# Projection pieces moved between steps, attention normalised in two halves, unread products left out

**Profiler page.** The page is one execution under the profiler, slowest core; times in us unless marked ns, Lnnn a source line. Parts: engine busy times, 40 slices in busy tenths (PEclk is TensorE's granted clock), DMA queues, the critical chain, the costliest instruction groups (busy, mean ns, idle before and its releaser), DMA issues.

```text
span 1162.1 us, 17967 instructions
## 1 busy us (share of the span) xinstructions
PE 1041.7 (90%) x7026; PEld 356.1 (31%) x7026; DVE 588.2 (51%) x948; ACT 862.3 (74%) x947; POOL 320.6 (28%) x359
## 2 busy tenths in 40 slices
PE   3298989999999999999999999999998999878866
PEld 2031223323333233323332333323331233214413
DVE  5040116555647365754655564736575364545373
ACT  2279888888888888888888888888888888880110
POOL 3670061233214131415123321414141002400320
PEclk8599999999999999999999999999999999988676
DMA  4946024722545233803472254523260045000400
GB/s 143 220 125 153 9 83 98 151 31 71 119 71 116 72 80 65 159 7 90 101 147 35 72 119 71 115 73 72 66 101 16 7 101 79 5 14 14 58 16 12
DMA packets 68876, 91.65 MB, mean 79 GB/s; under 512 B 9664, under 2 KB 49648, under 8 KB 68784
## 3 DMA queue, kind: packets, MB, share of 16 engines
q1 hardware_dynamic: 64608, 85.25, 33.3%
q0 software_dynamic: 2480, 4.12, 1.8%
q10 hardware_dynamic: 1696, 1.06, 0.4%
HBM read 50.74 MB, written 18.62 MB: 60 GB/s over the span
## 4 chain that ended last, share of the span: by engine, by line
PE 56%; ACT 17%; issue 14%; DVE 6%; DMA 3%; POOL 2%; ACTq 1%; SPq 0%; POOLq 0%; DVEq 0%
PE psum L861 55%; ACT probs L775 14%; DVE vs L1428 1%; DMA vs<-v_c 1%; ACT L832 1%; POOL xm L609 1%; ACT L775 1%; ACTq L299 1%; POOL vs L632 1%; POOL vs L623 1%; DMA q_stack<-q_stacked 1%; PE psum L951 1%; ACT xm L832 0%; ACT xm L829 0%; PE psum L882 0%
## 5 line engine op out<-in xcount | busy, mean ns | idle before, releaser
L775 ACT ACTIVATE probs<-psum 128x1024 f32<-128x1024 f32 (+1 forms) x832 | 798.5, 1022 | 184.8 <-PE psum L861 182.2
L861 PE MATMUL psum<-probs,v_aug 128*9 128x512 f32 (+1 forms) x3328 | 425.9, 603 | 1.3 <-DVE o_raw L1352 1.2
L861 PE MATMUL psum<-q_stack,k_stack 64*128 64x512 bf16 (+1 forms) x1750 | 323.6, 392 | 58.6 <-ACT probs L775 44.6
L861 PEld LDWEIGHTS psum<-q_stack,k_stack 64*128 64x128 bf16 (+1 forms) x1750 | 84.2, 95 | 476.9 <-ACT probs L775 384.4
L1435 DVE TENSOR_TENSOR_SCAN vs<-w_c,vs 128x514 f32<-128x514 f32 x64 | 102.6, 1602 | 21.6 <-POOL vs L623 17.0
L632 POOL TENSOR_TENSOR vs<-r_c,vs 128x512 f32<-128x512 f32 x64 | 86.5, 1361 | 95.5 <-DVE tmp L1412 53.9
L609 POOL TENSOR_TENSOR xm<-tmp,xa 128x512 f32<-128x512 f32 x40 | 45.5, 1156 | 226.4 <-DVE tmp L1404 226.4
L861 PEld LDWEIGHTS psum<-probs,v_aug 128*9 128x9 f32 (+1 forms) x3328 | 58.4, 89 | 149.3 <-issue 141.3
L1352 DVE COPY o_raw<-psum 128x512 f32<-128x512 f32 x32 | 22.1, 691 | 111.6 <-PE psum L861 111.6
L596 POOL TENSOR_TENSOR rstd<-moments,eps 128x2 f32<-128x2 f32 x24 | 4.7, 197 | 237.8 <-DVE moments L1370 237.8
L1404 DVE SCALAR_TENSOR_TENSOR tmp<-psum,chan,sx 128x256 f32<-128x256 f32 x80 | 33.7, 478 | 59.7 <-PE psum L861 58.8
(11 more groups left out here) (181 smaller groups left out, 1023.9 us busy)
## 6 DMA issues: line engine op xcount, KB each, us to landing
vs<-v_c SPq DMA_DIRECT2D x61, 257.0 KB, 7.3
ctx_t<-in_mask SPq DMA_DIRECT2D x8, 1601.0 KB, 6.6
k_stacked<-k_parts SPq DMA_DIRECT2D x48, 200.1 KB
ctx_t<-in_ctx_t SPq DMA_DIRECT2D x24, 400.0 KB, 6.3
k_stack<-k_stacked SPq DMA_DIRECT2D x31, 300.2 KB, 6.4
q_stack<-q_stacked SPq DMA_DIRECT2D x31, 192.0 KB, 6.8
q_stacked<-q_parts SPq DMA_DIRECT2D x88, 64.0 KB, 3.3
ctx_t<-in_ctx_t SPq DMA_DIRECT2D x8, 401.0 KB, 6.4
```

Of the source, the lines that this page charges most:

```text
L775: nc.scalar.activation(probs[turn_step % NP][t][0:w, :, :], ps[t][0:w, :, :], ACT.Exp).then_inc(exped.sem, 1)
L861: return nc.tensor.matmul(dst, lhsT, rhs, start=start, stop=stop)
```

**Starting point.**

- median of 3 runs: 1161.53 us
- the profiled execution: 1163.91 us
- its span in the trace: 1162.1 us
- TensorE matmul busy: 1041.7 us (90%)
- ScalarE busy: 862.3 us (74%)
- VectorE busy: 588.2 us (51%)
- GpSimd busy: 320.6 us (28%)
- granted TensorE clock, mean: 0.949

**Computes.**

```python
q = hidden_state @ Wq + bq                 # 32 heads of 8
k = encoder_hidden_state @ Wk + bk         # 8 heads of 8
v = encoder_hidden_state @ Wv + bv
scores = jnp.einsum('bkgld,bksd->bkgls', q, k) * scale + mask
attn = jax.nn.softmax(scores, axis=-1)
out = jnp.einsum('bkgls,bksd->bkgld', attn, v) # -> (b, l, 256)
x = out @ Wo + bo + hidden_state
x = (x - mu) * jax.lax.rsqrt(var + EPS) * gamma + beta
```

```python
xa = _ln(x, ln1_w, ln1_b)
sx = concat([first, xa[:, :-1]]) - xa                       # token shift
xxx = tanh((xa + sx * maa_x) @ maa_w1)                      # five parts of 32
xk, xw, xv, xr, xg = xa + sx * (maa_stack + xxx @ maa_w2)
w = exp(-exp(time_decay + tanh(xw @ td_w1) @ td_w2))
r, k, v, g = xr @ Wr.T, xk @ Wk.T, xv @ Wv.T, silu(xg @ Wg.T)
# over the tokens: out = r (u k v + s); s = k v + w s  (8 x 8 state per head)
og = groupnorm_per_head(out) * gn_w + gn_b
x1 = x + og * g @ Wo.T
xc = _ln(x1, ln2_w, ln2_b)
rr = sigmoid(xr2 @ Wfr.T); kk = square(relu(xk2 @ Wfk.T))
return x1 + rr * (kk @ Wfv.T)
```

**Change tried.**

- Piece 3 of the key and value projection of element f moves from step 42 to step 40, behind piece 2; its bias on VectorE moves ahead of the reciprocal of the group norm's deviation.
- The query projection of element f, is no longer whole in step 46 and in bank 7 but half in step 42 and half in step 46, in bank 5; its waits change with that, and VectorE reads bank 5. (Turning `xn` in step 48 then waits for the bias of all pieces instead of the scaled queries.)
- Step 42 joins `LIGHT`.
- `norm_attn` takes the reciprocal and the product for the first 128 queries and then for the other 128, with a signal after each, and step 4 multiplies each half with `w_o` as it comes.
- `keep_going` and its table are gone.

```diff
--- before.py
+++ after.py
@@ -49,16 +49,13 @@
 
 
 DIVIDED = (NC + 1, 3 * NC + 1)
-LIGHT = (2, 4, 8, 10, 12, 20, 24, 26, 28, 38, 48, 50)
-
+LIGHT = (2, 4, 8, 10, 12, 20, 24, 26, 28, 38, 42, 48, 50)
 
 KV_FIRST = (0, 1, 2, 3)
 KV_SECOND = (5, 6, 5, 6)
 KV_BANK = (5, 5, 6, 7)
-KV_STEP = [30, 32, 40, 42]
+KV_STEP = [30, 32, 40, 40]
 A_ROUND, B_ROUND = 33, 10
-
-FILLERS = {4: 12, 10: 24, 12: 7, 16: 6, 36: 2, 38: 3, 44: 13, 48: 11, 50: 8}
 LAST_SPREAD = ((0, 2, 4, 6, 7), (1, 3, 5))
 FIRST_KEYS = 32
 ATTN_STEP = (16, 30, 42)
@@ -245,7 +242,7 @@
         scored, exped, weighed = sig("scored", TILES), sig("exped", TILES), sig("weighed", STEPS)
         o_kept, attn_in = sig("o_kept", GROUPS), sig("attn_in", 64 * GROUPS)
         den_seen = sig("den_seen")
-        den_in, den_turned, attn_normed, wo_done = sig("den_in", 16 * GROUPS), sig("den_turned"), sig("attn_normed"), sig("wo_done", 2)
+        den_in, den_turned, attn_normed, wo_done = sig("den_in", 16 * GROUPS), sig("den_turned", LC), sig("attn_normed", LC), sig("wo_done", 2)
         xb_ready, x0_ready = sig("xb_ready"), sig("x0_ready")
         var_ready, eps_added, rstd_ready = sig("var_ready", 3), sig("eps_added", 3), sig("rstd_ready", 3)
         xn_ready, xt_turned, xa_ready, mix_ready = sig("xn_ready"), sig("xt_turned"), sig("xa_ready"), sig("mix_ready")
@@ -867,9 +864,9 @@
                     last = mm(bank(to)[:, 0:w], w_kv[:, e, :], ctx_t[:, e, at:at + w], e == 0, e == EC - 1)
                 last.then_inc(kv_proj.sem, 1)
 
-            def project_q(a, to):
+            def project_q(a, to, parts=range(EC)):
                 pe.wait_ge(xt_in.sem, xt_in.at(a))
-                for m in range(EC):
+                for m in parts:
                     for e in range(EC):
                         last = mm(halves(to)[:, m, :], w_q[:, e, P * m:P * m + P], x_t[:, e, :], e == 0, e == EC - 1)
                     last.then_inc(q_proj.sem, 1)
@@ -1018,15 +1015,8 @@
                         last = mm(halves(W_BANK[b is None])[:, m, :], td2[:, P * m:P * m + P], td_h[:, :])
                     last.then_inc(td2_done.sem, 1)
 
-            def keep_going(n):
-
-                for _ in range(n):
-                    mm(bank(0), k_stack[0][0:HALF, 0, 0:P], q_stack[0][0:HALF, 0, 0:2, :])
-
             def side(step, it, lo, general):
                 f, a, b, c, d = elements(it, lo)
-                if b is None and c is not None:
-                    keep_going(FILLERS.get(step, 0))
                 if d is not None and step == 0:
                     pe.wait_ge(xk2_ready.sem, xk2_ready.at(d))
                     product(wsq["Wfk"], xk2, 7, kk_done)
@@ -1035,8 +1025,9 @@
                         if c == lo and not general:
                             pe.wait_ge(late_in.sem, ALL_LATE)
                             pe.wait_ge(prepared.sem, 1)
-                        pe.wait_ge(attn_normed.sem, attn_normed.at(c))
-                        product_rows(attn_t, w_o, 5, wo_done)
+                        for lc in range(LC):
+                            pe.wait_ge(attn_normed.sem, attn_normed.at(c, lc + 1))
+                            product_rows(attn_t, w_o, 5, wo_done, (lc,))
                     elif step == 10:
                         pe.wait_ge(xn_ready.sem, xn_ready.at(c))
                         turn_rows(xn, 5, xt_turned)
@@ -1100,7 +1091,7 @@
                     elif step == 48:
                         pe.wait_ge(xn2_ready.sem, xn2_ready.at(c))
                         if f is not None:
-                            pe.wait_ge(q_scaled.sem, q_scaled.at(f))
+                            pe.wait_ge(kv_biased.sem, kv_biased.at(f))
                         turn_rows(xn, 7, xt2_turned)
                     elif step == 50:
                         pe.wait_ge(xr2_ready.sem, xr2_ready.at(c))
@@ -1183,9 +1174,14 @@
                         else:
                             pe.wait_ge(sub_reduced[0].sem, sub_reduced[0].at(a))
                         project_kv(f, n, KV_BANK[n])
-                    if step == 46:
-                        pe.wait_ge(kv_biased.sem, kv_biased.at(f))
-                        project_q(f, 7)
+                    if step == 42:
+                        if c is not None:
+                            pe.wait_ge(std_ready.sem, std_ready.at(c))
+                        else:
+                            pe.wait_ge(kv_biased.sem, kv_biased.at(f, 2))
+                        project_q(f, 5, (0,))
+                    elif step == 46:
+                        project_q(f, 5, (1,))
 
             def first_projection(a, general):
                 for n in range(NK):
@@ -1354,11 +1350,14 @@
             def norm_attn(b):
 
                 dve.wait_ge(den_in.sem, den_in.at(b))
-                nc.vector.reciprocal(den_t[:, :, :], den_t[:, :, :]).then_inc(den_turned.sem, 1)
-                dve.wait_ge(den_turned.sem, den_turned.at(b))
-                dve.wait_ge(attn_in.sem, attn_in.at(b))
-                nc.vector.tensor_tensor(attn_t[:, :, :], attn_t[:, :, :], den_t[:, :, :], ALU.mult)\
-                  .then_inc(attn_normed.sem, 1)
+                for lc in range(LC):
+                    part = slice(P * lc, P * lc + P)
+                    nc.vector.reciprocal(den_t[:, :, part], den_t[:, :, part]).then_inc(den_turned.sem, 1)
+                    dve.wait_ge(den_turned.sem, den_turned.at(b, lc + 1))
+                    if lc == 0:
+                        dve.wait_ge(attn_in.sem, attn_in.at(b))
+                    nc.vector.tensor_tensor(attn_t[:, :, part], attn_t[:, :, part], den_t[:, :, part], ALU.mult)\
+                      .then_inc(attn_normed.sem, 1)
                 nc.vector.tensor_reduce(den_low[:, b % B:b % B + 1], den_t[:, :, :], AX.XY, ALU.min).then_inc(den_seen.sem, 1)
 
             def row_moments(x, c, n):
@@ -1624,6 +1623,7 @@
                         keep_output(b, 2)
                     if f is not None:
                         bias_kv(f, 2, KV_BANK[2])
+                        bias_kv(f, 3, KV_BANK[3])
                     if c is not None:
                         dve.wait_ge(d_ready.sem, d_ready.at(c))
                         dve.wait_ge(std_ready.sem, std_ready.at(c))
@@ -1635,8 +1635,6 @@
                         link(last)
                         nc.vector.scalar_tensor_tensor(og[:, :, :], d_c[:, :, :], 0.5, g_c[:, :, :], ALU.mult, ALU.mult)\
                           .then_inc(og_ready.sem, 1)
-                    if f is not None:
-                        bias_kv(f, 3, KV_BANK[3])
                     if c is not None:
                         if it == B and not general:
                             raise_flag()
@@ -1645,7 +1643,7 @@
                         dve.wait_ge(x1_ready.sem, x1_ready.at(c))
                         row_moments(x1, c, 2)
                     if f is not None:
-                        scale_q(f, 7)
+                        scale_q(f, 5)
                     if c is not None:
                         scaled_rows(xn, x1, c, 2).then_inc(xn2_ready.sem, 1)
                         dve.wait_ge(xt2_turned.sem, xt2_turned.at(c))
```

**Outcome.** The kernel now needs 0.85% less time.

The kernel after takes 1153.18 us (median of 20 launches, 1147.36 to 1161.55) against 1161.67 us before (20 launches, 1158.51 to 1166.74). The ratio is 0.9915, 95% interval 0.9899 to 0.9932, or 9.9 us less (7.9 to 11.7).

What follows compares the result with a forecast made beforehand. TensorE was taken to bound the kernel up to 1050 us, then one chain through all engines. Terms -6 - 1.9 - 1.2 + 2.5 = -6.6 us, lowered to -5.5 us, gave 1156.0 us, range 1150.5 to 1162.5 us.

Steps and rivals of the forecast that it cites:

- Putting the piece of the key and value projection in front of TensorE's gap saves 1.2 us in each of five iterations.: Behind the group norm's square root, step 42's piece fills TensorE's 1.43 us gap: about 1.2 us per full iteration, 6 us.
- way to end slower: Filling the gap only moves idle time, and nearly all the last chain runs at half clock: near 1168 us; slower 0.09.
- The queries' halves and the interleaving move work without waits on them; I give them nothing.: Queries' projection in halves and interleaving at step 42: they move work without waits on them, so no gain.
- The reciprocal in two halves saves 1.9 us.: Last iteration: the output projection's first half runs under the second reciprocal, 1.9 us less; nothing in steady iterations.
- The unread products cost 1.2 us where they outlast a wait, and leaving them out costs 2.5 us by the clock.: Last iteration: without unread products 1.2 us less in all, but a later clock rise costs 2.5 us, 3.9 at worst.
- a gap filled is seldom wholly won: Reserve on the whole sum: the saving of 6.6 us was lowered to 5.5 us.

**Why the prediction was right or wrong.**

The prediction was 1156.0 us, 5.5 us less than before; measured were 1153.2 us, a ratio of 0.9915 or 9.9 us less, inside the range. Faster by over 0.5%, as it came out, had been given a chance of 0.45. Direction and size held, but the step that carried the sum was wrong, and that the time still came out inside the range is in part luck: moves to which the sum gave nothing brought what the piece was to bring.

**The main cause.** The moves of TensorE's work behind the square root of the group norm shorten the part with attention. Each full iteration (the five that still project keys, values and queries of a later element) takes 124.77 us instead of 125.93, and the kernel with these moves and nothing else took 1154.1 us, a ratio of 0.9933 (7.8 us less). That is most of the 9.9 us. They give ScalarE work without a break behind the square root, and the part that the gain hangs on is the interleaving of step 42, in which each product of weights and values stands between two score tiles instead of both products behind them. Without it, the piece of the key and value projection at its new place left a full iteration at 125.93 us; the interleaving alone made it 125.58 us, interleaving and piece 125.02 us, and the queries' first half with the earlier bias 124.77 us. In the two iterations with attention and no projection the interleaving is worth 0.80 us each at an equal clock. The launches scatter too much to rank these parts: the interleaving alone took 1155.3 us, a ratio of 0.994 (0.9918 to 0.9963), and with the piece added 1156.8 us, 0.9963 (0.9945 to 0.998). The queries' half without the interleaving was not run.

**"Putting the piece of the key and value projection in front of TensorE's gap saves 1.2 us in each of five iterations."** This is the step that failed. With that line alone a full iteration took 125.93 us, exactly as before, and the kernel 1164.9 us, a ratio of 1.0018. The gap of 1.43 us was filled, but the place from which the work was taken grew a wait of 0.96 us: TensorE's waits in the stretch stayed at 2.0 us. TensorE and ScalarE were waiting for each other in turns, and what ended the stretch was how soon ScalarE got its next score tiles. This is what the prediction had named as one half of its way to end slower, that filling the gap only moves the idle time. Only with the interleaving in place is the piece worth 0.56 us in an iteration. The saving of 1.16 us in each full iteration that I had expected did come, but as 0.35 us by the interleaving, 0.56 by the piece on top of it, and 0.25 by the queries' half and the earlier bias, which no run parts.

**"The queries' halves and the interleaving move work without waits on them; I give them nothing."** Wrong as well. Behind the gap the trace of the kernel before has another wait of TensorE, 0.53 us, and 2.7 us after it a wait of ScalarE of 0.87 us, in which ScalarE waits for scores while TensorE does 1.90 us of weighing. And in the two iterations with attention that have no projection to move, the trace after is 2.6 us shorter, and the interleaving is the only part of the change that acts there; some 1.6 us of that are its own (2 x 0.80) and 1.0 us is the clock. My sum had no term for them.

**"The reciprocal in two halves saves 1.9 us."** The mechanism was right, the term a little too large: 1.43 us in the trace, as VectorE needs 0.26 us more for two halves and the half product 2.09 us, and not half of 3.79. That steady iterations gain nothing by it fits: with the halves and without them a full iteration takes 124.77 us. In the launches two kernels that differ by the halves alone had ratios of 0.9924 and 0.9933, 1.0 us apart, within their intervals.

**"The unread products cost 1.2 us where they outlast a wait, and leaving them out costs 2.5 us by the clock."** The first term was too small (and even so more than its own two times 0.5 us): 2.1 and 0.65 us in the trace, since they ran at half clock. The second was too large: together the two terms made 1.3 us more, and leaving the products out of the kernel before gave a ratio of 0.9988 (0.9976 to 1.0001), 1.4 us less; putting them back into the kernel after gave 0.9924, against 0.9915 without them. That their absence lowers the clock was right: over the stretch behind the last copy of the attention output the mean granted clock is 0.67 without them and 0.73 with them in the kernel before, 0.73 and 0.78 in the kernel after. But they did not hold it where the path needed it: at one and the same product, the first one on `h_a`, it was at half in four of six traces with them and in one of two without. What the lower clock costs was not measured by itself; the 2.75 us saved less the 1.4 us measured leave some 1.3 us for it, an estimate from one trace and a ratio whose interval is as wide. The other half of the way to end slower, that nearly all of the last chain runs at half clock, did not come.

**The reserve that "a gap filled is seldom wholly won"** has a measured counterpart: moved forward, TensorE waits 0.43 us in each full iteration for VectorE's `xn`, which it did not do before.

The sum in the runs' terms: 7.8 us by the step moves, 1.4 by the halves, 1.4 by the unread products make 10.6 us, against 9.9 (7.9 to 11.7) measured. The 13.1 us between the two profiled spans overstate it: the stretch behind the last copy was 6.9 us shorter there, of which 1.4 us are the halves, 2.6 us what the trace of the kernel before without the unread products gained there, and the other 2.9 us for the most part the clock of that one execution.

**What to carry to other kernels.**

A gap of the busiest engine is worth filling only if the engine it waits for is kept fed behind it; where two engines wait for each other in turns, add up both engines' waits over the whole stretch, since work moved into one gap can open another where it was. Try the order of the producer's two kinds of work (score, weigh, score, weigh) before moving other work about. And compare a stretch that repeats, mark to mark and at the same granted clock, when single launches scatter by more than the effect.

**What the runs showed of the hardware.**

The granted clock of the last iteration is not settled by its own instructions. At one and the same product (the first one on `h_a`) it was at its upper level (2.4 GHz, 1.15 us for the sixteen matmuls) in three of eight traces and at the lower one (1.2 GHz, 2.09 us) in five, in kernels with the unread products and without them; the stretch from the last copy to the end then took 103.7 to 106.3 us or 108.7 to 111.9 us. The Trainium skill, page "TensorE: Matmul & The Clock Gate", section "Part 1: The HAM clock gate", says that the point at which the clock rises is run-variable, as the hardware watches activity in windows that do not start with the kernel. The traces agree that it varies; that windows are the reason, no run here shows.

Much of the scatter of the launches goes with it: of 24 launches of the kernel before, the two with the lowest mean granted clock, 0.946, took 1167.2 and 1167.7 us, and the nine at 0.954 took 1159.4 to 1161.2 us.

Also in the part with attention, where TensorE is nearly always busy, single stretches of 33.0 to 33.4 us between two copies stand among others of 31.4 to 31.7 us, in five of the eight traces and mostly at changing places: at 764 us in the kernel before (granted clock 0.89 from 764 to 780 us) and in the kernel before without the unread products, behind 855 us in the kernel after (0.83 from 870 to 880 us), none with the interleaving alone. In the kernel before and in the kernel after the clock fell right behind waits of TensorE for ScalarE, of 1.43 and 0.52 us in the one and of 0.96 and 0.53 us in the other; the same waits of 1.43 and 0.52 us at 643 us in the kernel before were followed by no fall.

The square root between two exponentials holds ScalarE for 3.3 us in all: table load 1.28 us, square root 0.69, table load 1.28, from 512.69 to 515.99 us in the kernel before, with the next exponential right behind. The Trainium skill, page "ScalarE: Activation LUTs", section "What ACT_TABLE_LOAD costs", has the 1283 ns of the load but some 2.66 us for a switch with its drain; this trace shows no such drain on ScalarE, and the measurement decides.
